# The order of the projection steps and the banks that they take, in the three wide attention stages of a four-layer network

## The edit

In the light and heavy stages (8 heads) the steps' order becomes q, v, k in place of q, k, v; the banks stay 0 and 1. In the fourth attention the order stays, the steps take banks 0, 1, 2, 3 in turn, and both output projections of a sequence go to bank 0. In all three, the scores no longer wait once for everything: the units in banks 0 and 1 wait for the steps of those two banks, then the units in banks 2 and 3 for theirs; the wait for the residual stands ahead of the pair that holds the projection's bank. At the first quad of a sequence the scores wait for all of its q and k steps.

```diff
-        def issued(s, lane):
+        def outs(i, s, bank, upto=0):
+            if not in_loop(i):
+                s, upto = 0, 0
             b, q = divmod(s, NQ)
-            return (b + 1) * NS // 2 + sum(1 for k in range(q) for g in groups[k] for j in g if j % 2 == lane)
+            each = steps.banks.count(bank)
+            here = [j for k in range(q) for g in groups[k] for j in g] + [j for g in groups[q][:upto] for j in g]
+            return total(i, NB * each, (b + 1) * each + sum(1 for j in here if steps.banks[j] == bank))
...
             def scores(i, s):
                 b, q = divmod(s, NQ)
                 pe.wait_ge(S["masked"], total(i, 4 * R, 4 * s) + CREDIT)
-                for lane in range(2):
-                    pe.wait_ge(S[f"step_out{lane}"], total(i, NB * NS // 2, issued(s, lane)) + CREDIT)
-                epilogue.wait_banks(pe, S, lambda lag: total(i, E, begun(s, lag)))
+                if q == 0:
+                    for bank in sorted({steps.banks[j] for j in range(NS) if steps.kinds[j] in "qk"}):
+                        last = max(j for j in range(NS) if steps.kinds[j] in "qk" and steps.banks[j] == bank)
+                        pe.wait_ge(S[f"step_out{bank}"], steps.nth_out(NB * i + b, last) + CREDIT)
                 for p in (0, 2):
+                    for bank in (p, p + 1):
+                        if bank in steps.banks:
+                            pe.wait_ge(S[f"step_out{bank}"], outs(i, s, bank) + CREDIT)
+                    if epilogue.bank_of(0) // 2 == p // 2:
+                        epilogue.wait_banks(pe, S, lambda lag: total(i, E, begun(s, lag)))
                     pair = hd.quads[q][p:p + 2]
...
             def project(i, s, e):
                 y = epilogue.bank_of(e)
                 masks_done(i, s, y)
+                if y in steps.banks:
+                    pe.wait_ge(S[f"step_out{y}"], outs(i, s, y, 2) + CREDIT)
...
-                    masks_done(i, b * NQ - NQ + j * NQ // NS, j % 2)
+                    masks_done(i, b * NQ - NQ + j * NQ // NS, steps.banks[j])
                 elif j >= len(FIRST):
-                    pe.wait_ge(S[steps.out_of(j)], steps.nth_out(0, j - len(FIRST)) + CREDIT)
+                    pe.wait_ge(S[steps.out_of(j - len(FIRST))], steps.nth_out(0, j - len(FIRST)) + CREDIT)
...
-                steps.pe(pe, core, B, S, FIRST[j % len(FIRST)] if first else sbank[j % 2], j, b, seq).then_inc(S["step_mm"], 1)
+                steps.pe(pe, core, B, S, FIRST[j % len(FIRST)] if first else sbank[steps.banks[j]], j, b, seq).then_inc(S["step_mm"], 1)
...
 class WideSteps:
-        self.kinds = ["q"] * n + ["k"] * n + ["v"] * n
-        self.engine = ["act"] * (2 * n) + ["dve"] * n
+        self.kinds = ["q"] * n + ["k"] * n + ["v"] * n if n > 2 else ["q"] * n + ["v"] * n + ["k"] * n
+        self.engine = ["dve" if kind == "v" else "act" for kind in self.kinds]
+        self.banks = [0, 1, 2, 3] * 3 if n > 2 else [0, 1] * 3
...
-        return f"step_out{j % 2}"
+        return f"step_out{self.banks[j]}"
...
-        return seq * (self.count // 2) + j // 2 + 1
+        return seq * self.banks.count(self.banks[j]) + self.banks[:j + 1].count(self.banks[j])
...
 class SelectedSteps(WideSteps):
-        self.kinds = ["g", "q"] + ["k"] * 2 + ["v"] * 2
-        self.engine = ["act"] * 4 + ["dve"] * 2
+        self.kinds = ["g", "q"] + ["v"] * 2 + ["k"] * 2
+        self.engine = ["dve" if kind == "v" else "act" for kind in self.kinds]
...
 class WideEpilogue:
-    def __init__(self, wo, bo=None):
-        self.wo, self.bo = wo, bo
+    def __init__(self, wo, bo=None, banks=(2, 3)):
+        self.wo, self.bo, self.banks = wo, bo, banks
...
     def bank_of(self, e):
-        return 2 + e % 2
+        return self.banks[e % 2]
...
 def l3_attention(core, ctx, next_weights=()):
-    wide_stage(core, ctx, 6, L3_WIDE, steps, WideEpilogue(weight(core, 6, "l3_wo"), weight(core, 6, "l3_bo")),
+    wide_stage(core, ctx, 6, L3_WIDE, steps, WideEpilogue(weight(core, 6, "l3_wo"), weight(core, 6, "l3_bo"), banks=(0, 0)),
```

More of the change, by code:

```diff
@@ L2533, in wide_stage @@
         S = {}
-        for s in ("x_copied", "step_mm", "step_out0", "step_out1", "scores", "masked", "shifted", "probs", "summed", "ghosted",
+        for s in ("x_copied", "step_mm", "step_out0", "step_out1", "step_out2", "step_out3", "scores", "masked", "shifted", "probs", "summed", "ghosted",
                   "recip", "normalized", "turned", "turned_out0", "turned_out1", "turned_out2", "turned_out3", "values",
@@ L2817, in step @@
                         dve.wait_ge(S[steps.out_of(j)], steps.nth_out(0, j) - 1 + CREDIT)
-                    steps.dve(dve, core, B, S, FIRST[j % len(FIRST)] if first else sbank[j % 2], j, b, seq
+                    steps.dve(dve, core, B, S, FIRST[j % len(FIRST)] if first else sbank[steps.banks[j]], j, b, seq
                               ).then_inc(S[steps.out_of(j)], 1)
@@ L2922, in step @@
                         act.wait_ge(S[steps.out_of(j)], steps.nth_out(0, j) - 1 + CREDIT)
-                    steps.act(act, core, B, S, FIRST[j % len(FIRST)] if first else sbank[j % 2], j, b, seq
+                    steps.act(act, core, B, S, FIRST[j % len(FIRST)] if first else sbank[steps.banks[j]], j, b, seq
                               ).then_inc(S[steps.out_of(j)], 1)
```

## The program it belongs to

```python
def light_local_attn(x, gamma, wq, wkv, wo):          # 8 heads of 64, windows of 128
    xn = rmsnorm(x, gamma)
    q = xn @ wq
    k, v = jnp.split(xn @ wkv, 2, axis=-1)
    ...
    attn = jax.nn.softmax(jnp.einsum('bwhid,bwhjd->bwhij', q, k), axis=-1)
    out = jnp.einsum('bwhij,bwhjd->bwhid', attn, v)
...
def _L3_attn_ref(inputs, Wqkv_w, Wqkv_b, Wo_w, Wo_b, ghost):   # 16 heads of 64, causal
    QKV = inputs @ Wqkv_w.T + Wqkv_b
    ...
    scores = jnp.einsum('bhqd,bhkd->bhqk', Q, K) / math.sqrt(HEAD_DIM)
    z = jnp.exp(scores - m)
    S = z / (jnp.sum(z, axis=-1, keepdims=True) + ghost.reshape(1, -1, 1, 1))
    A = jnp.einsum('bhqk,bhkd->bhqd', S, V)
    return A @ Wo_w.T + Wo_b
...
x = _layernorm(x + _L2_ffn_ref(x, ...), axis=-1)      # light + heavy
x = _layernorm(x + _L3_attn_ref(x, ...), axis=-1)
```

## Baseline

| | us |
|---|---|
| median of 3 runs (2628.51 to 2631.3) | 2630.11 |
| profiled execution | 2628.5 |
| its span | 2626.6 |

### One profiled run, no edit

One profiled execution on the slowest core, in us unless ns is written; L12 is line 12 of the kernel. 1 busy time (PEld: TensorE's weight loads), 2 busy tenths in 40 slices (PEclk: granted clock), 3 DMA queues, 4 the chain that ended last, 5 costly groups with the idle time before them and its releaser, 6 DMA issues. The chain is left out here.

```text
span 2626.6 us, 71958 instructions
## 1 busy us (share of the span) xinstructions
PE 2246.0 (86%) x21029; PEld 1745.9 (66%) x21029; DVE 1816.7 (69%) x8012; ACT 1440.3 (55%) x3429; POOL 1344.2 (51%) x1522
## 2 busy tenths in 40 slices
PE   6999997897999619699996998589979999999976
PEld 4677775455666419577774777467757777777755
DVE  3787876557888716478885899656646777777746
ACT  2555544225777507477774566355546666666614
POOL 3888885005777344478872656233324544444501
PEclk8999999898999859799998999799989999999978
DMA  3111111522000126300001000000010000000001
GB/s 105 48 50 51 49 47 50 118 45 85 17 15 15 60 78 184 89 2 0 0 0 42 2 1 0 1 2 1 0 24 2 1 0 0 0 0 0 0 1 33
DMA packets 73303, 80.00 MB, mean 30 GB/s; under 512 B 12476, under 2 KB 58809, under 8 KB 72828
## 3 DMA queue, kind: packets, MB, share of 16 engines
q1 hardware_dynamic: 70844, 73.40, 9.7%
q0 software_dynamic: 2304, 4.79, 0.5%
HBM read 48.81 MB, written 9.76 MB: 22 GB/s over the span
## 5 line engine op out<-in xcount | busy, mean ns | idle before, releaser
L1125 POOL TENSOR_TENSOR a_sm<-a_sm,a_top 128x512 f32<-128x512 f32 x512 | 521.0, 1042 | 176.3 <-DVE a_top L915 176.2
L915 DVE CUSTOM_DVE_ANT_0 a_sm<-bank,cst 128x128 f32<-128x128 f32 (+1 forms) x1024 | 297.8, 353 | 103.6 <-PE bank L774 85.8
L1042 ACT ACTIVATE a_pr<-a_sm 128x512 f32<-128x512 f32 x512 | 314.1, 630 | 67.5 <-POOL a_sm L1125 42.1
L1052 ACT ACTIVATE a_pt<-bank 128x512 f32<-128x512 f32 x432 | 241.0, 592 | 145.2 <-PE bank L788 143.3
L2994 POOL TENSOR_TENSOR a_pr<-a_sm,a_rden 128x512 f32<-128x512 f32 x192 | 197.3, 1049 | 228.1 <-DVE a_rden L2780 221.8
L788 PE MATMUL bank<-cst,a_pr 128*128 128x128 f32 x2304 | 307.9, 277 | 0.1
L788 PEld LDWEIGHTS bank<-cst,a_pr 128*128 128x128 f32 x2304 | 258.4, 142 | 29.0 <-issue 17.6
L2754 DVE CUSTOM_DVE_ANT_0 a_sm<-bank,cst 128x256 f32<-128x256 f32 (+1 forms) x512 | 149.9, 353 | 52.6 <-PE bank L2638 45.3
L808 PEld LDWEIGHTS bank<-a_pt,a_v 128*32 128x32 f32 x4608 | 118.0, 110 | 92.3 <-issue 81.7
L915 DVE CUSTOM_DVE_ANT_0 a_sm<-bank,bias 128x256 f32<-128x256 f32 (+1 forms) x512 | 146.1, 354 | 35.6 <-PE bank L774 34.0
L808 PE MATMUL bank<-a_pt,a_v 128*32 128x128 f32 x4608 | 156.1, 276 | 10.9 <-issue 5.2
(11 more groups left out here) (477 smaller groups left out, 5664.0 us busy)
## 6 DMA issues: line engine op xcount, KB each, us to landing
a_tr<-a_tt SPq DMA_DIRECT2D x340, 64.0 KB, 1.9
f_w<-in_l_w SPq DMA_DIRECT2D x40, 256.0 KB, 3.3
f_spread<-gate_rows SPq DMA_DIRECT2D x16, 512.0 KB, 8.1
W<-in_l_w SPq DMA_DIRECT2D x2, 2048.0 KB, 9.9
x_sorted<-in_l_blank SPq DMA_DIRECT2D x4, 660.0 KB
f_xin<-x_sorted SPq DMA_DIRECT2D x10, 264.0 KB, 3.4
a_rms<-rms_rows SPq DMA_DIRECT2D x17, 128.0 KB, 2.9
X<-in_x SPq DMA_DIRECT2D x4, 512.0 KB, 6.7
```

The costliest lines, as they stand in the source:

```text
L915: ins = dve.tensor_tensor_reduce(sm[j][:, m * kw:(m + 1) * kw], sbank[j][:, m * kw:(m + 1) * kw], mk, 1.0, 3.0e38, ALU.add, ALU.min, top[: ...
L1042: act.activation(pr[j][:, :], sm[j][:, :], ACT.Exp, scale=-1.0).then_inc(S["probs"], 1)
L1052: act.activation(pt[j][:, :], tbank[j % 2][:, :], ACT.Copy).then_inc(S[f"turned_out{j}"], 1)
L1125: pool.tensor_tensor(whole, whole, top[:, qt, a:a + m].unsqueeze(2).to_broadcast([P, m, kw]), ALU.subtract).then_inc(S["shifted"], 1)
```

## A guess before measuring

TensorE was taken to set the pace in all three stages, so idle time ahead of its matmuls counts. Gains of 22, 15 and 4 us sum to 41, less 1 for added waits: 2590 us, range 2579 to 2606.

## Timing with the edit

Faster: a run takes 2.3% less time than it did.

| | before | after |
|---|---|---|
| median, us | 2630.7 | 2566.57 (2565.0 to 2569.12) |
| profiled execution / its span | 2628.5 / 2626.6 | 2567.07 / 2565.2 |

The ratio is 0.9766, 95% interval 0.9754 to 0.9778 (the two medians alone give 0.9756). By the medians the kernel takes 64 us less, by the spans of the two profiled executions 61.4 us less, where 40 were forecast.

The account below looks back on a forecast made before the run.

Parts of the forecast that it names:

- TensorE's waits are what counts: All three stages: TensorE sets the pace, busy 514.7 of 546 us in the fourth attention, so idle time ahead of matmuls counts.
- Fourth attention, 22 us forecast: Fourth attention: three waits per sequence, one q step and two score slots, 1.45 us each sequence, 23 us over 16; counted 22.
- the first pair of scores covers the copies for the second pair: Fourth attention, split wait: half a score block (1 us) is longer than the 0.3 to 0.6 us that was missing.
- all added waits: Waits that the change adds: 1 us taken off the 41 us sum.
- How the gain comes about: Fourth attention: four banks leave the q step only the mask to wait for; the split wait covers the second pair's copies.
- Heavy stage, 15 us forecast: Heavy stage: the v step's 0.98 us wait per sequence for a k copy on ScalarE goes, 15 us.
- Light stage, 4 us forecast: Light stage: waits of 13.0 and 2.9 us, but VectorE is busy 201 of 234 us; counted 4 us.
- Slower by late k copies: Both 8-head stages: late k copies cost 2 us more per sequence, 32 times, 64 against 41 gained, 2653 us; slower 0.04.
- What the forecast had at nothing: Stretches forecast at 0 us, among them start to first light scores and last heavy scores to the fourth attention's first.

## Review

### Why the kernel became faster, and why the forecast fell short

**Main cause.** TensorE is busy 89 to 94% of each of the three stages before, and the change takes away waits of its matmuls for copies out of PSUM. By the two profiles the span fell by 61.4 us, 55.3 of them in the score stretches of the three stages: 32.6 in the fourth attention, 17.6 in the heavy stage, 5.1 in the light one. With the fourth attention's two banks put back alone the kernel took 2596.2 us, with the old orders put back alone 2593.8, against 2566.6 with both parts and 2628 to 2631 with neither. That both output projections of a sequence now go to bank 0 was not tested alone.

**That TensorE's waits are what counts: right.** In the fourth attention TensorE stood 24.2 us of 492.2 after the first sequence, and stands 2.0 of 464.4 after the change.

**Fourth attention, 22 us forecast, 32.6 measured: the term that was mis-sized.** The step that failed is the price of a wait. The forecast added up the idle time that the profile records ahead of the waiting matmuls, 1.45 us a sequence over 16 sequences, less 1 us. After the first sequence that idle time did go, 22.1 us of it, but the stretch became 27.8 us shorter. A wait cost more than its idle record, for two reasons that the timelines show. The matmuls before and behind it no longer overlap, and the longer lone matmuls count as busy: eight and four matmuls of the q steps ran as 1.89 and 1.13 us around the wait and take 2.76 us as one run of twelve. And one stand of 0.10 us, of the scores behind the q steps, has no record. From start to start the q step cost 0.85 us for 0.58 recorded, the scores behind it 0.17 for none, and the other two scores 0.65 for 0.58 and 0.33 for 0.26. So the excess differs from place to place.

With the q step's wait alone put back into the changed kernel, the steps around it took 3.43 us in place of 2.59, 0.84 us more for 0.58 recorded. The period of a sequence grew by 0.66 us on average, as the way from the scores behind the steps to the values then took 1.93 us in place of 2.18 and 2.05. The Trainium skill says in "TensorE: Matmul & The Clock Gate" (Part 2, the step on overlap) that one matmul's drain runs under the next one's fill. The trace agrees as far as the 2.76 us for twelve matmuls against 1.89 and 1.13 us go.

The forecast also said that the first pair of scores covers the copies for the second pair. Behind the k and v steps it does: from the scores to the values nothing was lost. Behind the q steps these 0.19 us a sequence came, 3.0 us over fourteen sequences, where 1 us had been put down for all added waits; the gain of 32.6 us is what is left after them. That the second pair waits a little for the last q copies is likely, as the loss is gone when the q step's wait gives the copies more time, but it is not shown; the 0.13 us that come in every second sequence stay open.

The other 4.8 us lie in the first sequence, which took 33.5 us and takes 28.7; the forecast gave it the 1.45 us of a sequence in the steady part. There the waits were longer, 0.6 to 2.1 us, as the stage was just filling. A part is the clock: before, the granted clock was 0.90 over that sequence, that is, partly at the 1.2 GHz level, and a block of scores took 3.79 us in place of 2.00 after TensorE had stood 2.06 and 1.13 us; after, it was 1.00. The change does not own that part. In the run with the old orders, where the fourth attention is the changed one and TensorE stood for 1.70 and 0.73 us at the same place as in the kernel after, the clock fell as well (0.70 in the ten microseconds from 1962.4 us) and the sequence took 30.5 us; in all five other kernels profiled the clock was 0.89 to 0.94 over this sequence. So about 3 us of the 4.8 are the change and about 2 are whether the clock fell.

**How the gain comes about: right, but neither part works alone.** The forecast gave the q step's wait to the four banks and the scores' waits to the split. With four banks and one wait for all of them the kernel took 2604.2 us, and the stretch after the first sequence 493.4 us, no less than the 492.2 of before: the q steps no longer waited 0.58 us, but the scores behind them waited 1.02 us, for ScalarE's copies end no sooner. With two banks and the split wait it took 2596.2 us, and the fourth attention's scores 523.4 us against 525.7. Only both together reach 493.1. The Trainium skill advises in "Perfetto Trace Analysis" (Optimizing Tensor Performance, Matmuls) to rotate independent matmul groups through PSUM banks so that copies run under the next group's matmuls. Here the rotation alone gave nothing (493.4 against 492.2 us), until the next group waited only for the banks that it writes (464.4 us).

**Heavy stage, 15 us forecast, 17.6 measured: right, a little low.** The v copy falls into a gap of VectorE and the step's wait of 0.90 us went. From the output projection to that step it took 1.95 us in one sequence before and takes 0.89 now: again more than the record, 1.06 us.

**Light stage, 4 us forecast, 5.1 measured: the size near, by an estimate without a sum.** The wait moved more than it went. TensorE's 13.0 us for a k copy became 4.8 us for a v copy, and its 2.9 us ahead of the scores became 8.2 us for the k copies, which ScalarE now does behind the descent's exponential. That is 2.9 us net; another 2.6 us that the scores stood before for no cause that the profile shows are gone too.

**Slower by late k copies: did not come about.** In the heavy stage the scores wait 2.4 us for k copies in all, and in the light stage 8.2, far from 2 us a sequence in each.

**What the forecast had at nothing.** 2.5 us lie between the heavy stage and the fourth attention's first scores; 0.99 us of them was the first scores' wait for a v copy, which they do not need. 3.5 us lie ahead of the light stage, in code that the change does not touch. The first light scores start at 1429.6 to 1435.1 us in the six kernels profiled here, without an order by kernel; I count this as scatter, though nothing here tells its cause. Of the 21.4 us by which the two profiles exceed the forecast, these two places make 6.0, the fourth attention 10.6, the heavy stage 2.6 and the light stage 1.1.

### What to carry to other kernels

On an engine that is busy nearly all the time, price a wait by the distance between the starts of the work on both sides with and without it, not by the idle time recorded ahead of the stalled instruction. A larger rotation of banks pays only if the consumer's wait is split to match: look for the next point at which the engine waits for the same copies, for that is where the gain is given back. And when a wait is for a copying engine that is busy at that moment, reorder the steps so that the engine that has a gap then does the copy.

### What the hardware showed that was not expected

The same 4128 matmuls at a granted clock of 1.00 were 468.0 us of busy time with the waits between them and 462.4 without. So the busy time that the profile records can itself contain a part of the cost of waits, and a stretch with 4.9% idle time (24.2 of 492.2 us) could be made 5.6% shorter with the same work. How much depends on where the waits stand: with four banks and one wait for all of them, TensorE stood 30.3 us of 493.4, all of it ahead of scores, and the busy time was 463.1 us. There a wait of 1.02 us made the way from the transposes to the scores 1.09 us longer, hardly more than its record.
